# First batch's query masks, three loads, the last pair's order and the first sent rows of a two-layer attention and expert kernel

### What does this kernel compute?

```python
xn = layernorm(x)
# layer 0: causal attention without softmax, product of two score matrices
s1, s2 = q1 @ k1.T, q2 @ k2.T            # q, k rotated; per head
s = where(causal, s1 / 8 * (s2 / 8), 0) @ v @ Wout.T
# gate: sigmoid scores, top 2 of 8 experts, gelu experts, plus a shared one, divided by its largest |value|
x = x + s * silu(moe0(xn))
xn = layernorm(x)
# layer 1: softmax attention over every fourth key and the 17 nearest, then o_w, o_b
s = softmax(mask(q @ k.T)) @ v @ o_w + o_b
# gate: top 2 of 8 experts with a capacity, relu experts
x = x + s * silu(moe1(xn))
```

### Which lines change?

- Start: the first batch's masked queries of the first kind are made by VectorE (`first_masks`), between two evacuations of logits and values. ScalarE makes only those of the second kind, ahead of its last evacuation. The first value copy and the bf16 copy of the identity matrix come later in ScalarE's program, and the three loads issued by ScalarE (`upb`, and the routing constants `low` and `ones`) are issued by SyncE behind the zero filling.
- Routing and sending: two pieces of the routing stand in step 49 and the last of those ahead of the slots in step 55, not 57; GpSimd sends rows from step 56 on, not 58.
- End: at `t` = 31 `keep_second` stands ahead of `gate_last` and `combine_last`. At `t` = 32 the last pair is combined, gated, and multiplied with the kept batch 30 and with the output bias for batch 31, and added to the residual (`offset_last`), ahead of the last division; behind the projection only the product of its result with the gate and one addition are left, on one batch (`end_last`). GpSimd no longer waits for its moments in batch 31.

```diff
@@ route_step
-        return {25: 1, ..., 49: 1, 51: 1, 55: 1, 57: 1}.get(u, 0)
+        return {25: 1, ..., 49: 2, 51: 1, 55: 1}.get(u, 0)
@@ scatter_steps
-    for u in range(58, NU):
+    for u in range(56, NU):
@@ sync_program, behind the zero filling
+    e.wait_ge(s.const, 96)
+    e.dma_start(m.upb[:], a["up_b"].rearrange("e (p j) -> p e j", j=4)).then_inc(s.upb, 16)
+    e.dma_start(m.r0.low[:], a["c_low"].bitcast(BF16)).then_inc(s.const, 16)
+    e.dma_start(m.r0.ones[:], a["c_ones"].bitcast(BF16)).then_inc(s.const, 16)
     e.wait_ge(s.zero, 272)
@@ gpsimd_program
-            slot_moment(e, s, t, n)
+            if t < NB - 1:
+                slot_moment(e, s, t, n)
@@ scalar_program
         if k == 9:
             e.wait_ge(s.const, 96)
-            query_masks(e, m, s, 0, 0, range(4))
+            e.wait_ge(s.qm, 1)
+            query_masks(e, m, s, 0, 1, range(4))
...
-    query_masks(e, m, s, 0, 1, range(4))
-    value_copy(e, m, s, 0)
-    e.copy(m.identb[:], m.ident[:])
-    e.dma_start(m.upb[:], a["up_b"].rearrange("e (p j) -> p e j", j=4)).then_inc(s.upb, 16)
-    route_consts(e, m, s, m.r0)
     for u in range(-1, NU + 4):
...
             e.activation(m.SC[:], m.SC[:], ACT.Exp, scale=-1.0).then_inc(s.gate_exp, 1)
+            value_copy(e, m, s, 0)
             continue
...
+        if u == 2:
+            e.copy(m.identb[:], m.ident[:])
@@ new functions of VectorE
+def first_masks(e, m, s):
+    e.wait_ge(s.rq, 1)
+    e.wait_ge(s.const, 96)
+    for j in range(4):
+        i = e.tensor_scalar(m.QM[0][:, 0, j, :], m.RQ[0][:], m.mk[j], None, ALU.mult)
+    i.then_inc(s.qm, 1)
...
+def offset_last(e, m, s, o):
+    p = NP - 1
+    z, at = p % NF, 4 * (p % (KEPT // 2))
+    U, X, W = m.ZU[z], m.ZX[z], m.ZE[z]
+    e.wait_ge(s.fex, p + 1)
+    e.wait_ge(s.given, 2 * p + 1)
+    o.mark(e.tensor_tensor(W[:, 0:2, :], U[:, 0:2, :], m.SS[:, at:at + 2, :], ALU.mult))
+    o.mark(e.tensor_tensor(W[:, 2:4, :], U[:, 2:4, :], bcast(m.OB, 1, 2), ALU.mult))
+    o.wait()
+    e.wait_ge(s.zx[z], 16 * (p // NF + 1))
+    e.tensor_tensor(X, W, X, ALU.add).then_inc(s.given, 1)
+
+def end_last(e, m, s, o):
+    p = NP - 1
+    z = p % NF
+    U, X, W = m.ZU[z], m.ZX[z], m.ZE[z]
+    e.wait_ge(s.o1, NB)
+    e.wait_ge(s.given, 2 * p + 2)
+    o.mark(e.tensor_tensor(W[:, 2:4, :], m.PS[6][:, 0:256].rearrange("p (c n) -> p c n", c=2), U[:, 2:4, :], ALU.mult))
+    o.wait()
+    e.wait_ge(s.fx, p)
+    e.tensor_tensor(X[:, 2:4, :], W[:, 2:4, :], X[:, 2:4, :], ALU.add).then_inc(s.fx, 1)
@@ vector_program
     logits_kept(e, m, s, 6)
+    first_masks(e, m, s)
     logits_kept(e, m, s, 7)
...
+        if t == NB:
+            combine_last(e, m, s, o, NP - 1)
+            gate_last(e, m, s, NP - 1)
+            offset_last(e, m, s, o)
+            divide_second(e, m, s, t - 1)
+            end_last(e, m, s, o)
+            break
         if t >= 1 and t - 1 != MOE_AFTER:
             divide_second(e, m, s, t - 1)
+        if t == NB - 1:
+            keep_second(e, m, s, t - 1)
         for p in pairs_combined(t - 1)[1]:
             gate_last(e, m, s, p)
         for p in pairs_combined(t)[0]:
             combine_last(e, m, s, o, p)
-        if t >= 1 and t - 1 != MOE_AFTER:
+        if t >= 1 and t - 1 != MOE_AFTER and t < NB - 1:
             keep_second(e, m, s, t - 1)
...
         for p in pairs_combined(t)[0]:
             gate_last(e, m, s, p)
-            if p == NP - 1:
-                sum_last(e, m, s, p)
```

More of the change, by code:

```diff
@@ L55, in route_step @@
     if u < 61:
-        return {25: 1, 27: 1, 31: 1, 33: 1, 37: 1, 39: 1, 43: 1, 45: 1, 49: 1, 51: 1, 55: 1, 57: 1}.get(u, 0)
+        return {25: 1, 27: 1, 31: 1, 33: 1, 37: 1, 39: 1, 43: 1, 45: 1, 49: 2, 51: 1, 55: 1}.get(u, 0)
     return 1 if u % 6 in (1, 3) else 0
@@ L744, in gpsimd_program @@
             sum_last(e, m, s, p)
-def route_consts(e, m, s, r):
-    e.dma_start(r.low[:], m.a["c_low"].bitcast(BF16)).then_inc(s.const, 16)
-    e.dma_start(r.ones[:], m.a["c_ones"].bitcast(BF16)).then_inc(s.const, 16)
+    assert pairs_combined(NB) == ([NP - 1], []) and not pairs_combined(NB - 1)[1]
 def turned_copies(e, m, s, k):
@@ L1371, in sum_last @@
     e.wait_ge(s.given, 2 * p + 2)
-    if p == NP - 1:
-        e.wait_ge(s.fx, p)
     e.tensor_tensor(U, U, m.SS[:, at:at + 4, :], ALU.mult).then_inc(s.taken, 1)
```

### Where does the old version spend its time?

One profiled execution on the slowest core, in us unless ns is written; L12 is line 12 of the kernel. 1 busy time (PEld: TensorE's weight loads), 2 busy tenths in 40 slices (PEclk: granted clock), 3 DMA queues, 4 the chain that ended last, 5 costly groups with the idle time before them and its releaser, 6 DMA issues.

```text
span 1733.1 us, 49769 instructions
## 1 busy us (share of the span) xinstructions
PE 1639.5 (95%) x19353; PEld 1180.7 (68%) x19353; DVE 986.4 (57%) x2079; ACT 986.4 (57%) x2043; POOL 827.0 (48%) x906
## 2 busy tenths in 40 slices
PE   7899999999999999999999899899889999999996
PEld 5444555555547999998777566565557999996664
DVE  6788998777762222223999676454443222226786
ACT  6666766676664444445555465555555444445774
POOL 7333587877773555553122102656553555552332
PEclk9999999999999999999999899999999999999999
DMA  9900003000006777873342100111112223323433
GB/s 317 416 9 2 10 30 96 29 25 29 28 30 183 228 233 229 231 232 107 110 145 68 52 3 14 39 38 38 37 36 58 87 86 94 86 64 90 118 106 93
DMA packets 172423, 170.05 MB, mean 98 GB/s; under 512 B 20800, under 2 KB 139584, under 8 KB 169248
## 3 DMA queue, kind: packets, MB, share of 16 engines
q1 hardware_dynamic: 151440, 128.76, 24.7%
q0 software_dynamic: 16832, 34.64, 5.8%
q10 hardware_dynamic: 3920, 3.46, 0.7%
HBM read 97.16 MB, written 69.63 MB: 96 GB/s over the span
## 4 chain that ended last, share of the span: by engine, by line
PE 84%; issue 5%; DVE 4%; ACT 3%; POOL 3%; DMA 1%; another core or an unknown queue 0%; SPq 0%; ACTq 0%; DVEq 0%; POOLq 0%
PE ps L1800 14%; PE ps L1791 13%; PE ps L1594 11%; PE ps L1618 5%; PE ps L1750 4%; PE ps L1685 4%; PE ps L1558 4%; PE ps L1722 4%; PE ps L1839 3%; PE ps L1754 3%; PE ps L1827 3%; PE ps L1559 3%; PE ps L1731 3%; ACT s_PX L854 2%; PE ps L1689 2%
## 5 line engine op out<-in xcount | busy, mean ns | idle before, releaser
L597 POOL DMA_INDIRECT xd<-s_XN,s_slots x256 | 250.7, 979 | 132.5 <-issue 73.3
L788 ACT ACTIVATE s_S<-ps 128x512 f32<-128x512 f32 x384 | 209.2, 595 | 152.5 <-PE ps L1594 143.6
L1455 DVE TENSOR_TENSOR s_PP<-ps,s_S 128x1024 f32<-128x1024 f32 x192 | 234.5, 1221 | 87.8 <-PE ps L1594 53.8
L1594 PE MATMUL ps<-s_QM,s_KK 32*128 32x512 f32 x1536 | 242.6, 644 | 7.3 <-ACT s_S L788 4.3
L854 ACT ACTIVATE s_PX<-ps,s_scl 128x1024 f32<-128x1024 f32 x128 | 135.6, 1110 | 196.7 <-PE ps L1731 196.7
L1305 DVE TENSOR_REDUCE s_RS<-ps 128x8 f32<-128x1024 f32 x128 | 150.7, 1219 | 152.3 <-PE ps L1689 143.4
L614 POOL DMA_INDIRECT yd<-s_Y,s_to x142 | 135.9, 957 | 137.7 <-DVE s_to L1392 100.3
L869 ACT ACTIVATE s_HH<-ps,s_LG 128x256 f32<-128x256 f32 x284 | 123.2, 473 | 137.2 <-PE ps L1791 137.2
L630 POOL TENSOR_SCALAR_AFFINE_SELECT s_S<-s_S 128x1024 f32<-128x1024 f32 x128 | 140.2, 1095 | 126.5 <-ACT s_S L788 120.0
L614 POOL DMA_INDIRECT yd<-s_XN,s_to x128 | 122.5, 957 | 131.4 <-DVE s_to L1392 104.3
L869 ACT ACTIVATE s_XN<-ps,s_b1s 128x256 f32<-128x256 f32 x256 | 112.9, 473 | 126.5 <-PE ps L1791 122.4
(11 more groups left out here) (222 smaller groups left out, 3022.8 us busy)
## 6 DMA issues: line engine op xcount, KB each, us to landing
s_W<-in_up_w SPq DMA_DIRECT2D x71, 256.0 KB
s_W<-in_down_w SPq DMA_DIRECT2D x71, 256.0 KB
s_X<-xd SPq DMA_DIRECT2D x135, 132.0 KB
xd<-s_zero SPq DMA_DIRECT2D x16, 1056.0 KB, 18.1
s_YG<-yd SPq DMA_DIRECT2D x32, 256.0 KB, 3.7
s_XN<-yd SPq DMA_DIRECT2D x32, 256.0 KB, 3.6
yd<-s_zero SPq DMA_DIRECT2D x7, 1056.0 KB, 28.0
s_DBt<-in_down_b SPq DMA_DIRECT2D x71, 64.0 KB
```

Of the source, the lines that this page charges most:

```text
L597: e.indirect_dma_start(out=xd, out_offset=bass.IndirectOffsetOnAxis(ap=m.slots[:, k, i:i + 1], axis=0), in_=m.XNp[:, i, 0:C + 1], in_offse ...
L788: e.mul(m.S1[u % 3][:, t * 512:(t + 1) * 512], m.PA[:, t * 512:(t + 1) * 512], 1.0 / 64.0).then_inc(s.ev1, 1)
L1455: e.tensor_tensor(m.PP[u % 4][:], m.PB[u % 2], m.S1[u % 3][:], ALU.mult).then_inc(s.prod, 1)
L1594: return e.matmul(out, m.KK[k][32 * r:32 * r + 32, kind, kc * P:(kc + 1) * P], m.QM[k][32 * r:32 * r + 32, kind, :, qc * P:(qc + 1) * P], ...
```

### What were the times without the change?

| what | value |
|---|---|
| time before, median of 3 runs | 1743.2 us (1742.96 to 1744.46) |
| the profiled execution's own time | 1734.32 us |
| its span in the trace | 1733.1 us |
| granted TensorE clock, mean | 0.99 |
| TensorE matmul busy | 1639.5 us (95%) |
| VectorE busy | 986.4 us (57%) |
| ScalarE busy | 986.4 us (57%) |
| GpSimd busy | 827.0 us (48%) |
| the chain that ended last: PE / issue / DVE / ACT / POOL / DMA | 84 / 5 / 4 / 3 / 3 / 1% |

### Faster or slower?

About level: a run takes 0.46% less time than it did.

The changed kernel took 1735.51 us, median of 5 runs (1733.05 to 1737.95), against 1743.2 us of the kernel before (median of 5, 1742.81 to 1745.88): ratio 0.9954, 95% interval 0.994 to 0.9967, so 5.8 to 10.5 us faster.

What follows compares the result with a forecast made beforehand. TensorE is busy for 95% of the span, so gains come only where it waits, at the first attention's start and in the last 18 us: 1.3 + 2.9 + 0.3 = 4.5 us, so 1738.7 us, range 1735.8 to 1741.8.

Steps and rivals of the forecast that it cites:

- The sending: End of first attention: earlier rows gain 0, since the experts' first transposition waited for the attention's last copy, not for rows.
- The start: Start of first attention: ScalarE's first score copy starts near 52.7 us, all steps follow it, about 1.3 us gained.
- The end: Last 18 us: 2.9 us gained behind the last division and 0.3 us by its earlier start.
- Behind the division: Last division to last addition: two half-column operations behind the projection, about 1.0 us with waits; 2.9 us gained of 6.96.
- Ahead of it: Before the last division: weighing about 1.3 us earlier, mostly lost to some 3.1 us of added operations; 0.3 us gained.
- The other side: First attention: earlier rows on GpSimd and the doubled routing piece cost some 7 us, about 1746 us; slower had chance 0.05.

### Why was the prediction too small?

The main cause of the measured gain (1743.2 to 1735.51 us, ratio 0.9954) is the one part to which the prediction gave nothing: the earlier sending of rows, which alone gave 3.8 us (1.4 to 6.2 us). The new start gave 2.6 us, the new end nothing. The steps named are those of the first attention, each counted from one product of VectorE (it multiplies the two score matrices) to the next.

**The sending, forecast at 0: this step failed.** The prediction reasoned that the experts' first transposition waits for the attention's last copy and not for rows, so that it doesn't matter when the sending ends. The first half is true (it still waits for that copy after the change, 0.47 us). The conclusion isn't: the sends were not late, they were in the way. In the kernel before, the last four, GpSimd's indirect DMAs that carry rows to the experts, stood back to back in step 187, and that step took 5.75 us; from the product of step 186 to that of step 191 it took 15.45 us, as TensorE then ran at half its clock for 6 us as well. With only the sending moved, step 187 took 2.13 us and the stretch 10.12 us, 5.3 us less, and the kernel got faster by 0.22% (0.08 to 0.36%). With the sending begun as before and only the last four sends placed apart, the stretch took 10.52 us, and the kernel got faster by 0.37% (0.24 to 0.5%). So it was the placing of these four sends back to back that cost, not the late end of the sending. Part of it was lost again elsewhere in the attention: from its seventh product to the experts, the three kernels with the four sends together took 459.5 to 460.7 us and five without 454.8 to 457.5 us. The lines were in the trace of before: TensorE, ScalarE and VectorE idle for 3.0 to 4.5 us each and all at once for 2.3 us, beside four GpSimd rows 1.26 us apart. The prediction looked only at which wait ended last at the handover, and a hold 15 us ahead of it was passed over.

**The start, forecast at 1.3 us: the wait was right, its price in clock was left out.** The loads that ScalarE issued, and the value copy and half of the masks, went out of the way of its first copy of scores, which TensorE waited for. The prediction put that copy at about 52.7 us. It began at 53.08 us, 1.05 us earlier than the 54.13 us of before. Before, TensorE waited 2.25 us, and its granted clock from 55 to 60 us was 0.66 (part of it at the lower level, 1.2 GHz); after, it waited 0.77 us and the clock stayed at 1.00. The first six steps took 15.92, 16.86, 15.91 and 18.57 us in the four kernels with the old start, and 14.93 or 14.94 us in those with the new one: 1 us or more, on top of the earlier copy. With the start alone changed the kernel got faster by 0.15% (0.05 to 0.24%), 2.6 us (0.9 to 4.2 us): twice the forecast as measured, though the interval holds the 1.3 us as well. By the Trainium skill, "TensorE: Matmul & The Clock Gate", Part 1, the throttled state is the default and activity releases it; the trace agrees, with 0.66 behind the longer wait and 1.00 behind the shorter one.

**The end, forecast at 3.2 us (2.9 behind the division, 0.3 ahead of it): nothing came of it.** Behind the division the count was nearly right: 4.41 us from its start to the last addition, where 4.1 us was expected and 6.96 us measured before; 0.5 us of that is the projection at half clock, 1.22 us instead of 0.71 us. Ahead of it the count failed, though its first step came true: the weighing that had waited for batch 30's kept result started 1.3 us earlier, as forecast (+2.17 us instead of +3.51 us from the first exponents of batch 31). The division should have started 0.3 us earlier and started 3.2 us later, at +14.58 us instead of +11.36 us. The combination of a pair was counted at its duration in the trace of before, where GpSimd stood idle beside it. Now GpSimd no longer waits for batch 31's scores, and its two 512-column operations for each of pairs 13 and 14 run beside VectorE's four multiplications, which then take 2.93 us instead of 0.87 us (0.28, 1.33, 0.27 and 1.29 us one by one, with no semaphore waited for between them). The first of the two pairs, combined late, also delays tanh, and tanh the last exponents. With the end alone changed the ratio was 1.0 (0.999 to 1.0011). With GpSimd's four operations cut to one column in 128 (the rest of these sums left out) and every wait kept, the multiplications took 0.87 us, the division started at +10.7 us, and the whole stretch from those exponents to the last addition took 14.6 us instead of 19.0 us, where it was 18.3 us before the change. So the step that failed is the price of a combination: the new order without the collision is 3.7 us shorter than the old one, near the 3.2 us forecast. With GpSimd held back until batch 31's scores, other operations of VectorE were caught (3.24 us instead of 1.14 us), and the stretch was 18.1 us. By the Trainium skill, "SBUF — State Buffer", section "SBUF: two separate sides", VectorE and GpSimd share a pair of ports that one of them holds for a whole instruction while the other blocks, when VectorE's operation runs in a two-port mode or reads two inputs from SBUF (against a GpSimd operation that reads SBUF); the traces agree, since the four multiplications end at 1718.23 us, 0.09 us behind GpSimd's second operation at 1718.14 us.

**The other side** (rows sent earlier and the doubled routing piece hold up the first attention by some 7 us): it did not come. The fuller step 49 made its batch of six steps 0.49 us longer (15.58 us instead of 15.09 us), and with the earlier sending alone the kernel still got faster.

The sum of the parts by timed runs: 2.6 us for the start, 3.8 us for the sending, 0 for the end, so 6.4 us, where 7.7 us (5.8 to 10.5 us) was measured. That the forecast of 4.5 us came this near is luck: 3.2 us claimed at the end did not come, and 3.8 us at the sends and 1.3 us at the start were not seen.

What stays open: how these four sends stopped the other engines. Four in a row are not enough: in the second attention they stand eight times in every trace, with TensorE idle for 0.8 us at most beside them in the trace of before. In the trace VectorE's and ScalarE's next operations are released 2 us and more behind the modelled end of the matmuls they wait for. Whether the matmuls or only their signals are late can't be told from it, and whether the hold needs the last batch, or what else stands in that step, wasn't tried. Three sends stand together 16 times in the first attention of the trace of before, and one of these steps (177) is long too, 4.10 us; with the sending begun two steps earlier that step takes 2.5 us and another (171) 3.9 to 4.1 us instead of 2.45 us, so this shorter hold only moved.

### What carries over to other kernels?

Work that is off the path isn't free: look for places where several engines idle at once, name what the remaining engine does there, and try it apart, and measure a stretch longer than the hold, since part of a gain can be lost again behind it. When an order is changed so that an idle engine may run earlier, list what it will now run beside, and price VectorE's SBUF work beside GpSimd's SBUF work as one after the other. A wait taken from in front of TensorE can be worth more than its length, as the clock behind it shows (0.66 and 1.00), and a wait added at the end cost in the same way (a projection of 1.22 us instead of 0.71 us).

### What did the runs show of the hardware?

- GpSimd's SBUF operations stop VectorE's: four TENSOR_SCALAR of 128 columns took 2.93 us beside two GpSimd operations of 1.28 and 1.32 us, and 0.87 us beside ones of 0.21 and 0.29 us. Four SCALAR_TENSOR_TENSOR took 3.24 us instead of 1.14 us. The time is inside single instructions (1.33 us instead of 0.28 us).
- Four indirect sends back to back, 1.26 us apart, went with a stop of TensorE, ScalarE and VectorE that made one step of the first attention 3.6 us longer, in all three traces that have such a row there, and in none of the five others. Eight such rows in the second attention of every trace went with none like it (TensorE idle for 0.8 us at most in the trace of before, 1.1 us in that of the changed kernel).
- Behind that stop and behind the 2.25 us wait at the start, TensorE was granted its lower clock: 0.50 from 520 to 526 us, 0.66 from 55 to 60 us.
- The same program on another chip: the kernel before took 1734.99 us in one set of runs and 1743.65 us in the other.
